# Graph attention: row sums from the exponential's accumulator instead of products with ones

## The diff under test

The exponential also writes its row sums, through the accumulator, to `row_sum`. A new step `invert` takes the reciprocal of a quad's 128x8 sums and copies them 32 times side by side to `row_inv`. `weigh` keeps the 16 matmuls with the features; the 16 with ones are replaced by two matmuls of `row_inv` with the identity. `divide` copies the spread inverses from PSUM to SBUF and multiplies. The copies of the transposed blocks are shared out by `k % 2` instead of `k % 5`: 32 on DVE and 32 on ACT.

```diff
@@ -193,8 +193,8 @@
         st_parts = sb_early("st_parts", [TR, 2, N], F32R)
         edge_min = sb_early("edge_min", [P, RING, 2])
         neg_rstd = sb_early("neg_rstd", [P, T])
-        one_w = sb_early("one_w", [P, GO])
-        g_scale = sb_early("g_scale", [P, N])
+        row_sum = sb_early("row_sum", [P, 2, NT, QUAD])
+        row_inv = sb_early("row_inv", [P, 2, NT, QUAD, GO])
         g_out = sb_early("g_out", [P, 2, N])
         g_exp = sb_early("g_exp", [P, N])
         g_pos = sb_early("g_pos", [P, 2, N])
@@ -295,7 +295,7 @@
 
             "st_ready", "feat_ready", "feat_copied", "st_copied", "adj_ready",
             "adj_bias", "z_ready", "z_copied", "z_rest", "z_pool", "z_dve", "edge_done", "alpha_done", "alphaT_ready",
-            "alphaT_act", "alphaT_dve", "av_done", "g_norm", "g_max", "g_exps", "g_elu",
+            "alphaT_act", "alphaT_dve", "row_inv", "av_done", "g_norm", "g_max", "g_exps", "g_elu",
             "x1_ready", "x1_added",
 
             "rstd_done", "norm_done", "normT_ready", "normT_copied",
@@ -345,7 +345,7 @@
             return S["alphaT_dve" if copied_by_dve(k) else "alphaT_act"], len(mine)
 
         def copied_by_dve(k):
-            return k % 5 in (1, 3)
+            return k % 2 == 1
 
         Q_BANK, S_BANK, PT_BANK, O_BANK, W_BANK = bank[0:2], bank[2:4], bank[4], bank[5], bank[6:8]
 
@@ -622,12 +622,15 @@
                         pe.wait_ge(S["feat_copied"], r + 1)
                     if j >= 2:
                         pe.wait_ge(S["g_norm"], j - 1)
-                    for cols, w in ((slice(0, N), lambda mc, h: feat[r % 2][:, mc, h * GO:(h + 1) * GO]),
-                                    (slice(N, 2 * N), lambda mc, h: one_w[:])):
-                        for mc in range(NT):
-                            for h4 in range(QUAD):
-                                mm = pe.matmul(OB[j % 2][h4 * GO:(h4 + 1) * GO, cols], w(mc, QUAD * c + h4),
-                                               alphaT[:, j % 2, h4, mc, :], start=mc == 0, stop=mc == NT - 1)
+                    for mc in range(NT):
+                        for h4 in range(QUAD):
+                            h = QUAD * c + h4
+                            pe.matmul(OB[j % 2][h4 * GO:(h4 + 1) * GO, 0:N], feat[r % 2][:, mc, h * GO:(h + 1) * GO],
+                                      alphaT[:, j % 2, h4, mc, :], start=mc == 0, stop=mc == NT - 1)
+                    pe.wait_ge(S["row_inv"], j + 1)
+                    for nt in range(NT):
+                        mm = pe.matmul(OB[j % 2][:, N + nt * P:N + nt * P + P],
+                                       row_inv[:, j % 2, nt].rearrange("p h o -> p (h o)"), ident[:], start=True, stop=True)
                     mm.then_inc(S["av_done"], 1)
 
                 def turn_x1(r):
@@ -1003,9 +1006,13 @@
 
                 def exps(k):
                     act.wait_ge(S["edge_done"], k + 1)
+                    j = k // QUAD
+                    if j >= 2:
+                        act.wait_ge(S["row_inv"], j - 1)
                     for nt in range(NT):
                         ins = act.activation(alpha[:, k % RING, nt * N:nt * N + N], alpha[:, k % RING, nt * N:nt * N + N],
-                                             ACT.Exp, bias=edge_min[:, k % RING, nt:nt + 1], scale=-1.0)
+                                             ACT.Exp, bias=edge_min[:, k % RING, nt:nt + 1], scale=-1.0,
+                                             accum_out=row_sum[:, j % 2, nt, k % QUAD:k % QUAD + 1])
                     ins.then_inc(S["alpha_done"], 1)
 
                 def copy_T(k):
@@ -1511,7 +1518,6 @@
 
                 chain.link(dve.memset(wst0[:], 0.0))
                 chain.link(dve.memset(wst1[:], 0.0))
-                dve.memset(one_w[:], 1.0)
                 dve.wait_ge(S["gat_in"], 16 * 5)
                 for j, at in enumerate((GH, 0)):
                     chain.link(dve.tensor_tensor(wa_tmp[0:FC, j, :], w0[:], avec[0:FC, j, :], ALU.mult))
@@ -1573,12 +1579,20 @@
                     dve.tensor_copy(alphaT[:, j % 2, k % QUAD].rearrange("p m n -> p (m n)"), PTB[k % 2][:]
                                     ).then_inc(S["alphaT_dve"], 1)
 
+                def invert(j):
+
+                    dve.wait_ge(S["alpha_done"], QUAD * j + QUAD)
+                    if j >= 2:
+                        dve.wait_ge(S["av_done"], j - 1)
+                    chain.link(dve.reciprocal(row_sum[:, j % 2], row_sum[:, j % 2]))
+                    dve.tensor_copy(row_inv[:, j % 2], bcast(row_sum[:, j % 2], 3, GO)).then_inc(S["row_inv"], 1)
+
                 def divide(j):
 
                     layer, c = j // QUADS // B, j % QUADS
                     dve.wait_ge(S["av_done"], j + 1)
-                    chain.link(dve.reciprocal(g_scale[:], OB[j % 2][:, N:2 * N]))
-                    dve.tensor_tensor(g_out[:, j % 2, :], OB[j % 2][:, 0:N], g_scale[:], ALU.mult
+                    chain.link(dve.tensor_copy(g_pos[:, j % 2, :], OB[j % 2][:, N:2 * N]))
+                    dve.tensor_tensor(g_out[:, j % 2, :], OB[j % 2][:, 0:N], g_pos[:, j % 2, :], ALU.mult
                                       ).then_inc(S["g_norm"], 1)
                     dve.wait_ge(S["g_norm"], j + 1)
                     dve.tensor_scalar(g_pos[:, j % 2, :], g_out[:, j % 2, :], bT1[:, layer, c:c + 1], -1.0,
@@ -1615,6 +1629,8 @@
                         neighbours(r)
                     if (r := starts_in(k, 4)) is not None:
                         prep(r)
+                    if (j := quad_at(k, -2)) is not None:
+                        invert(j)
                     if (j := quad_at(k, 1)) is not None:
                         divide(j)
                     if (j := quad_at(k, 2)) is not None:
```

## The program it belongs to

```python
def gat_layer(x, adj, W, a_self, a_neigh, b):
    feat = jnp.einsum('nf,hfo->hno', x, W)
    attn_self = jnp.einsum('hno,ho->hn', feat, a_self)
    attn_neigh = jnp.einsum('hno,ho->hn', feat, a_neigh)
    e = attn_self[:, :, None] + attn_neigh[:, None, :]
    e = jax.nn.leaky_relu(e, LRELU_ALPHA)
    e = e + MASK_VAL * (1.0 - adj)[None, :, :]
    alpha = jax.nn.softmax(e, axis=-1)
    out = jnp.einsum('hnm,hmo->hno', alpha, feat) + b[:, None, :]
    out = jnp.transpose(out, (1, 0, 2)).reshape(out.shape[1], -1)
    return jax.nn.elu(out)
...
x = x + _L0_xattn_ref(ctx_512, _layernorm(x, axis=-1), ...)   # 2 layers, 4 graphs
x = x + _L0_ffn_ref(_layernorm(x, axis=-1), ...)              # sparse mixture
# then a learned adjacency, an attention with 32 heads and a mixture of 33 experts
```

## Baseline

| What | Value |
|---|---|
| Kernel, median of 3 runs (lowest to highest) | 1193.59 us (1190.17 to 1197.03) |
| The profiled execution: time, span | 1190.06 us, 1188.3 us |
| Busy in the span: PE, DVE, ACT, POOL | 1068.7, 869.6, 593.4, 433.5 us |
| Stretch 22 to 227 us (graph attention), 205 us: PE, DVE, ACT, POOL busy | 174.3, 159.6, 116.5, 113.2 us |
| Granted TensorE clock, 22 to 227 us and 227 us to the end | 0.80, 0.95 |
| Transposes of `alpha`, L612, in the whole span | 256, mean 333 ns |
| Exponential of `alpha`, L1007, in the whole span | 128, mean 501 ns |
| Transposed copies: ACT L1016, DVE L1573 | 38 of 583 ns, 26 of 684 ns |

### Profiler output for the unedited kernel

The page is one execution under the profiler, slowest core; times in us unless marked ns, Lnnn a source line. Parts: engine busy times, 40 slices in busy tenths (PEclk is TensorE's granted clock), DMA queues, the critical chain, the costliest instruction groups (busy, mean ns, idle before and its releaser), DMA issues.

```text
span 1188.3 us, 20176 instructions
## 1 busy us (share of the span) xinstructions
PE 1068.7 (90%) x6074; PEld 860.7 (72%) x6074; DVE 869.6 (73%) x2584; ACT 593.4 (50%) x1554; POOL 433.5 (36%) x378
## 2 busy tenths in 40 slices
PE   3988888585999947988999999999998999999997
PEld 2555555363666625877999999999997888888887
DVE  5887777731777556986777777777786988888877
ACT  2656565322333325665778877776784222222221
POOL 2656465126000056862634443222251232333321
PEclk9978786756999978999999999999999999999999
DMA  8900000101112131010101200000000111111111
GB/s 263 353 1 1 1 1 1 60 32 63 45 45 85 49 107 44 2 40 6 36 1 46 62 2 2 1 2 1 1 28 14 41 41 52 48 45 53 40 53 35
DMA packets 55570, 53.58 MB, mean 45 GB/s; under 512 B 5520, under 2 KB 48976, under 8 KB 55488
## 3 DMA queue, kind: packets, MB, share of 16 engines
q1 hardware_dynamic: 52768, 47.27, 12.7%
q0 software_dynamic: 1536, 4.20, 1.1%
q10 hardware_dynamic: 1184, 1.11, 0.3%
HBM read 43.38 MB, written 9.18 MB: 44 GB/s over the span
## 4 chain that ended last, share of the span: by engine, by line
PE 76%; DVE 11%; ACT 4%; issue 3%; POOL 3%; DMA 1%; SPq 0%; DVEq 0%; ACTq 0%; POOLq 0%
PE bank L56 12%; PE bank L57 12%; PE bank L58 12%; PE bank L904 6%; PE bank L925 4%; PE bank L629 4%; PE bank L798 4%; PE bank L806 3%; PE bank L823 3%; PE bank L914 3%; PE bank L612 2%; PE bank L926 2%; DVE g_scale L1580 2%; PE bank L598 1%; POOL x_rows L1341 1%
## 5 line engine op out<-in xcount | busy, mean ns | idle before, releaser
L1376 POOL TENSOR_TENSOR rot_s<-swap,rq 128x512 f32<-128x512 f32 x64 | 89.6, 1401 | 167.4 <-ACT swap L1183 167.2
L1059 ACT ACTIVATE silu<-bank 128x512 f32<-128x512 f32 x66 | 39.4, 597 | 173.7 <-PE bank L58 173.7
L1973 DVE TENSOR_TENSOR o_ring<-bank,o_ring 128x256 fp32r<-128x256 f32 x128 | 54.2, 423 | 88.7 <-ACT o_ring L1214 87.6
L1198 ACT ACTIVATE prob<-prob,pmin 128x128 f32<-128x128 f32 (+1 forms) x256 | 113.2, 446 | 8.2 <-DVE pmin L1954 8.2
L1765 DVE SCALAR_TENSOR_TENSOR xs<-bank,wt,xs 128x256 f32<-128x256 f32 x264 | 109.0, 475 | 0.1
L904 PE MATMUL bank<-kv,norm 128*128 128x128 f32 (+1 forms) x512 | 105.5, 329 | 3.7 <-DVE norm L1947 3.7
L1324 POOL TENSOR_TENSOR gate_r<-gate_w,gate_r 128x256 fp32r<-128x256 f32 x31 | 36.0, 1163 | 175.5 <-ACT gate_r L1052 175.5
L1308 POOL TENSOR_SCALAR rest<-alpha 128x512 f32<-128x512 f32 x32 | 69.0, 2156 | 79.3 <-ACT alpha L997 77.9
L1214 ACT ACTIVATE o_ring<-bank 128x256 fp32r<-128x256 f32 x128 | 48.4, 378 | 83.6 <-PE bank L926 83.5
L1966 DVE TENSOR_SCALAR prob<-prob,pinv 128x128 f32<-128x128 f32 (+1 forms) x256 | 81.3, 362 | 4.5
L56 PE MATMUL bank<-wo_r,o_ring 128*128 128x256 f32 x256 | 84.3, 329 | 0.0
(11 more groups left out here) (291 smaller groups left out, 3178.1 us busy)
## 6 DMA issues: line engine op xcount, KB each, us to landing
gate_w<-in_Wg SPq DMA_DIRECT2D x33, 128.0 KB, 2.1
up_w<-in_Wu SPq DMA_DIRECT2D x33, 128.0 KB, 2.3
down_w<-in_Wd SPq DMA_DIRECT2D x33, 128.0 KB, 2.3
w_all<-in_w_gate SPq DMA_DIRECT2D x8, 512.0 KB, 10.7
w_all<-in_w_up SPq DMA_DIRECT2D x8, 512.0 KB, 10.5
w_all<-in_w_down SPq DMA_DIRECT2D x8, 512.0 KB, 10.7
wq_g<-in_Wq SPq DMA_DIRECT2D x4, 1024.0 KB, 5.0
wo_g<-in_Wo SPq DMA_DIRECT2D x4, 1024.0 KB, 5.8
```

Source lines behind the costliest of these rows:

```text
L1198: ins = act.activation(prob[:, u % 4, nt * P:nt * P + (nt + 1) * P], prob[:, u % 4, nt * P:nt * P + (nt + 1) * P], ACT.Exp, bias=pmin[:, u ...
L1376: pool.tensor_tensor(rot_s[:, m % 2].rearrange("p (b n) -> p b n", b=2), swap[:, m % 2].rearrange("p (b n) -> p b n", b=2), bcast(tab[:, 1 ...
```

## On the chip

The kernel now needs 2.5% less time.

| | before | after |
|---|---|---|
| Median of 6 runs (lowest to highest) | 1193.6 us (1190.17 to 1197.03) | 1168.88 us (1154.02 to 1175.52) |
| Ratio to before, 95% interval | | 0.9753 (0.9723 to 0.9783) |
| Profiled execution: time, span | 1190.06, 1188.3 us | 1154.02, 1152.2 us |
| Last multiplication of a division starts at | 226.8 us | 192.4 us |

The medians are 25 us apart; by the ratio, which leaves out the slowest run of the changed kernel as a slow one, it is 2.5% or 29 us. The changed kernel spreads over 21 us from run to run, the one before over 7 us, and the profiled execution is the fastest of its six: its trace tells of the mechanism, and the size is read from the medians and ratios.

A forecast was written before the change was run, and what follows sets the result against it. Graph attention was taken to go at the pace of a loop (turned edge weights, products, division, next edges, exponential), no engine full. Gains of 33 us less 16 given back made 17: 1176 us, eight times in ten within 1161 to 1190.

The forecast's parts named there:

- The reciprocal becomes a copy: Graph attention, division: a 0.42 us PSUM copy replaces the 1.77 us reciprocal; 24.6 us on the chain less 6.8, 18 gained.
- Half of the products go, two small ones come: Graph attention, weighting products: 23.9 us removed from the chain, 8.7 us added by two 128x128 products a quad; net 15 gained.
- Accumulator reads: ACT's exponential: 128 reads of 0.19 us, 24 us busy, 5 on the chain; 9 us lost with the delayed copies.
- Six more copies on DVE: Graph attention: six more transposed copies go from ACT to DVE, costing 2 us.
- The inverse would not be waited for: TensorE's spreading products: the inverse is asked for two units before use, so TensorE should not wait for it.
- The way to the other side, a sinking clock: Graph attention: TensorE idles more, clock sinks towards 1.2 GHz, reads count 24 us, products' gain lost: 1200 us; slower given 0.08.

## Review

### Why the prediction was right, and where its terms were not

The prediction was 1176 us, 17 us of gain, within 1161 to 1190. Measured: 1168.9 us, ratio 0.9753 (0.9723 to 0.9783), 25 to 29 us of gain. The direction and the range held, and nearly the whole gain is in graph attention, as forecast: the stage's last division starts 34.4 us earlier in a trace whose span is 36.1 us shorter.

**The main cause is the shorter division at the end of each quad.** DVE does in 0.42 us (a copy from PSUM) what took 1.76 us (a 128x256 reciprocal), 16 times. With the wide reciprocal put back into the changed kernel it took 1204.6 us: 36 us came back, more than the whole gain. With the products with ones put back as well it took 1222.0 us, 28 us more than the kernel before, and from there the shorter division alone brought it to 1170.6. So the sum of the prediction, 17 us, came near by terms that were off both ways: it had about 42 us of gross gains and 25 us of costs, the two spreading products included, and the runs show 53 us and 28.

Step by step:

- *The reciprocal becomes a copy, 18 us gained.* Right in kind and half the size: 36 us by medians, 40 by ratios, and 51 us where the products with ones are still there. The step that failed is the way it was priced: the share of the chain that the instruction had, less the copy's time, as if the loop around it stayed as it was. It didn't. At a quad's end DVE waits, in program order, for TensorE's products, then divides, and only then forms the edges of the next unit, from which ACT's exponential and TensorE's next transposes follow. DVE waited for TensorE 29.7 us in the stage before the change and 14.1 us after it; with the long division put back it waited 39.0 us. That is 25 us of waiting beside 21 us of work, between two executions that are 54 us apart, where the medians are 36. Moving the long division one unit later took the wait down to 3.7 us, and the time from 1204.6 to 1186.8 us, with the work of every engine unchanged.
- *Half of the products go, two small ones come: 15 us gained.* This term was too large for the kernel as it came out. With the 8 products with ones (16 records) a quad put back into the changed kernel it took 1170.6 us, 2 us more (6 by the ratios), where the prediction had 23.9 us for them. Put back beside the long division they cost 17 us (1222.0 against 1204.6). So the two terms are not independent, and the prediction, which counted both from the same chain, added them as if they were. Why the products are nearly free beside the short division is not shown: with them there DVE still waited 27.1 us for TensorE. The two spreading products were under-priced as well, at 0.55 us a quad: they took 0.64 us at the higher clock and 1.22 at the lower, being fp32 matmuls of two records each, where the transposes that gave the price have one. At the higher clock a quad's products went from 1.91 to 1.64 us, which is 4 us in 16 quads and not 15.
- *Accumulator reads, 9 us lost.* The kernel before with the reads alone took 1200.2 us, 6.4 us more. Each read is 0.195 us long but overlaps the exponential: the next one starts 0.49 us after the last and not 0.39, so ACT loses 0.10 us and not 0.19.
- *Six more copies on DVE, 2 us lost.* With the old sharing the changed kernel took 1165.9 us, 3 us less by medians and 4 us more by ratios: nothing resolved.
- *The inverse would not be waited for.* Right: the stage's waits list none of TensorE for it; DVE forms it, in one quad, at 101.15 to 101.85 us and the products that spread it start at 106.3 us.
- *The way to the other side, a sinking clock.* It went up, 0.80 to 0.91. In the kernels with the long division it was 0.69 to 0.80 in the stage, with the short one 0.89 to 0.91, save for 0.77 where an extra reciprocal held DVE as long. (The terms named for that side, 15 us more of reads and 15 us of products lost, add up to 1206 us and not to 1200.) In the kernel before, the clock fell from 2.4 to 1.2 GHz while TensorE stood idle for 2.68 us. By the Trainium skill, "TensorE: Matmul & The Clock Gate", section "What's actually happening", the full clock is granted only while TensorE has been busy and is halved after idleness; that fall agrees. The busy share of the stage does not tell the level: TensorE was busy 88% of it at 0.91 after, 85% at 0.80 before, and 87% at 0.69 with the long division put back, where each matmul takes longer and so fills the time. How much of the 36 us is the slower clock, and how much the waits would be at a fixed clock, no run here separates: with the long division TensorE was busy 191 us for what took it 151 with the short one, the transposes took 373 ns on average and not 319, and the wait for TensorE holds that difference in it. Moving the long division raised the clock as well, to 0.79. That stays open.

Two accounts tried on the way did not hold. ACT waited 72 us for the divided output with the long division. Taking ACT out of that line (its output exponential one step later) brought this to 7.6 us, and the time stayed at 1204.6: ACT then waited 74.5 us for the next edge terms. DVE's work had grown by 17 us in that run, so a small gain may be hidden in it, but not 36 us. Taking 22 us of copies off DVE with the long division in place brought only 4 us, so DVE's total load was not the limit either.

### What to carry to other kernels

- Where engines pass units round in program order, price an instruction by what stands behind it in line, and look for the wait in front of it: shortening it can also shorten the wait. Here 21 us less work on DVE was worth 36 us, with a higher TensorE clock in that sum.
- Terms taken from one chain don't add. The same products cost 17 us beside a long division and 2 to 6 beside a short one.
- Invert sums while they are small, or move the division one step on: with the long division kept, moving it with the output exponential and the elu behind it brought 18 us in this stage. It was not tried together with the change.

### What the runs showed of the hardware

- A reciprocal on DVE goes by columns, steeply: 195 ns for 8, 952 for 128 (another stage of the kernel before), 1346 for 192, 1757 for 256, about 6.3 ns a column. A copy from PSUM takes 422 ns for 256 columns and 684 for 512, about 1.0 ns a column. By the Trainium skill, "VectorE: DVE Perf Modes", section "First, the fixed hardware budget", the reciprocal is an iterative divide with a repeat count of 8; the slope, six times that of the copy, agrees with an operation that passes each element several times.
- DVE stood still beside GpSimd. An elu of 0.41 us took 1.50 us when it began 0.2 us after a GpSimd addition of 1.41 us, and averaged 1362 ns over 8 in that kernel. By the Trainium skill, "SBUF — State Buffer", section "SBUF: two separate sides", the two share a port pair that one of them holds for a whole instruction, when DVE's has two SBUF inputs and GpSimd's reads SBUF; the trace agrees, since the elu ended 0.29 us after the addition. It makes timing experiments impure. With a reciprocal of 1.35 us a quad added to the changed kernel, DVE's other operations took 20 us more in the stage; with the long division put back, moving the output exponential one step later made DVE's edges take 14 us more.
- A read of ACT's accumulator shows as 195 ns and costs about 0.10 us of ACT's sequence: two 128x256 exponentials start 0.49 us apart with a read between them and 0.39 us without.
- With the long division put back, TensorE stood at 1.2 GHz from 120 to 139.8 us, 19.8 us in which its records leave no gap.
